# Causal attention with a mixture of experts: the rows' norm, the shared product, the down products and one addition moved to other places of a head

**Profiler page.** One profiled execution on the slowest core, in us unless ns is written; L12 is line 12 of the kernel. 1 busy time (PEld: TensorE's weight loads), 2 busy tenths in 40 slices (PEclk: granted clock), 3 DMA queues, 4 the chain that ended last, 5 costly groups with the idle time before them and its releaser, 6 DMA issues. The chain is left out here.

```text
span 1871.1 us, 49363 instructions
## 1 busy us (share of the span) xinstructions
PE 1714.5 (92%) x19153; PEld 1308.9 (70%) x19153; DVE 1371.6 (73%) x3120; ACT 1094.4 (58%) x2363; POOL 1120.0 (60%) x1007
## 2 busy tenths in 40 slices
PE   4689898989989999998889999999999899999997
PEld 3467676767666767676666667777777677777775
DVE  8677766767666676766555555688888789888885
ACT  2556564656555655565555555666666566666664
POOL 1247676768666767773322232577777677777753
PEclk8799898989998999999999999999999999999999
DMA  9366665746464545566566765688898899889976
GB/s 372 105 131 125 113 128 108 129 84 99 78 110 77 94 83 83 90 99 134 125 145 154 154 131 125 130 147 140 149 162 147 146 165 145 145 146 163 148 114 116
DMA packets 687688, 245.12 MB, mean 131 GB/s; under 512 B 638480, under 2 KB 675745, under 8 KB 686560
## 3 DMA queue, kind: packets, MB, share of 16 engines
q1 hardware_dynamic: 649792, 189.45, 57.6%
q0 software_dynamic: 18432, 33.64, 7.8%
q10 hardware_dynamic: 19232, 18.88, 3.4%
HBM read 57.11 MB, written 50.46 MB: 57 GB/s over the span
## 5 line engine op out<-in xcount | busy, mean ns | idle before, releaser
L514 POOL TENSOR_TENSOR prob<-prob 128x128 f16<-128x128 f32 (+7 forms) x512 | 654.8, 1280 | 625.4 <-ACT prob L964 616.3
L957 ACT ACTIVATE prob<-prob,nmax 128x128 f32<-128x128 f32 (+7 forms) x512 | 396.9, 775 | 561.0 <-DVE prob L1452 533.2
L811 PE MATMUL ps_s<-kT,qT 128*128 128x512 f16 (+3 forms) x2304 | 460.0, 327 | 3.5 <-DVE prob L1452 3.5
L826 PE MATMUL ps_o<-probT,vh 128*128 128x256 f16 (+1 forms) x3840 | 452.0, 274 | 1.9 <-DMA probT<-prob 1.9
L1452 DVE TENSOR_SCALAR_CACHE_REDUCE prob<-ps_s,neg_scale 128x128 f32<-128x128 f32 (+7 forms) x512 | 413.9, 810 | 20.4 <-PE ps_s L813 19.5
L826 PEld LDWEIGHTS ps_o<-probT,vh 128*128 128x128 f16 x3840 | 380.1, 102 | 68.2 <-issue 13.0
L964 ACT CAST prob<-prob 128x128 f16<-128x128 f32 (+7 forms) x512 | 341.3, 667 | 2.1
L811 PEld LDWEIGHTS ps_s<-kT,qT 128*128 128x128 f16 x2304 | 202.4, 98 | 145.3 <-DVE prob L1452 3.7
L1481 DVE SCALAR_TENSOR_TENSOR resid<-ps_y,yscale,resid 128x256 f32<-128x256 f32 x512 | 223.0, 477 | 8.8 <-PE ps_y L849 2.8
L849 PE MATMUL ps_y<-wo,oT 128*128 128x256 f16 x1536 | 210.3, 273 | 18.4 <-DVE resid L1481 10.4
L634 PEld LDWEIGHTS ps_t<-xT,wq 128*128 128x128 f16 x6144 | 203.7, 100 | 26.0 <-issue 12.6
(11 more groups left out here) (181 smaller groups left out, 1674.0 us busy)
## 6 DMA issues: line engine op xcount, KB each, us to landing
dispatched<-zeros SPq DMA_DIRECT2D x16, 512.0 KB, 14.5
probT<-prob SPq DMA_TRANSPOSE x512
ex<-dispatched ACTq DMA_DIRECT2D x16, 512.0 KB, 4.3
expert_out<-eo ACTq DMA_DIRECT2D x32, 256.0 KB, 2.7
eup<-in_L_ffn_w_up_dram SPq DMA_DIRECT2D x64, 64.0 KB, 2.9
dispatched<-xn,slot_idx POOLq DMA_INDIRECT x192
xn_columns<-xnth SPq DMA_DIRECT2D x24, 128.0 KB
got<-expert_out,slot_idx POOLq DMA_INDIRECT x192
```

What stands on the lines that cost most here:

```text
L514: pool.tensor_tensor(low_cols(j), prob_cols(j).rearrange("p (r k) -> p r k", k=P), high_cols(j), ALU.subtract).then_inc(p_low, 1)
L811: pe.matmul(s_cols(j, lo, hi), qT[:, u, a, j * P:(j + 1) * P], kT[:, u, c, lo:hi], start=(n == 0), stop=(n == 2 and hi < w))
L826: mm = pe.matmul(ps_o[:, lo:2 * P], vh[:, u, a, r * D:(r + 1) * D], probT[:, PT_AT[c] + 2 * r + s, lo:], start=(r + n == 0), stop=(r == 2 ...
L957: nc.scalar.activation(prob_cols(j), prob_cols(j), ACT.Exp, bias=nmax[:, j:j + 1], scale=-1.0, accum_out=rsum[:, i % 2, j:j + 1]).then_inc ...
```

**Timings so far.**

| | before |
|---|---|
| time, median of 3 runs | 1863.39 us (1862.64 to 1864.16) |
| the profiled execution's own time | 1872.88 us |
| its span | 1871.1 us |
| PE (TensorE matmul) busy | 1714.5 us, 92% |
| VectorE (DVE) busy | 1371.6 us, 73% |
| ScalarE (ACT) busy | 1094.4 us, 58% |
| GpSimd (POOL) busy | 1120.0 us, 60% |
| mean granted TensorE clock | 0.961 |

**Reference program.**

```python
xn = layernorm(x)
# attention: note the reshape of q, which packs 16 heads of 64 tokens into one "head" of 1024 rows
q = (xn @ Wq + bq).reshape(b, h, t, dh)
k = (xn @ Wk + bk).reshape(b, t, h, dh).transpose(0, 2, 3, 1)
v = (xn @ Wv + bv).reshape(b, t, h, dh).transpose(0, 2, 1, 3)
weights = softmax(q @ k * scale + causal_mask)
attn = (weights @ v).transpose(0, 2, 1, 3).reshape(b, t, h * dh) @ Wo + bo
# feed-forward: a shared expert and the six routed ones
y_s, g_s = split(xn @ w_shared_up)
shared = silu(g_s) * y_s @ w_shared_down
scores = sigmoid(xn @ w_gate); topk_idx = top_k(scores, 6)
x_disp = scatter(xn by expert and slot)             # a slot past 128 is dropped
g_r, v_r = split(x_disp @ w_up)
out_r = silu(g_r) * v_r @ w_down
routed = sum(out_r[expert, slot] * w)
out = x + attn + shared + routed
```

**Patch.** Four places are changed. GpSimd normalises the rows of an odd pair after softmax blocks 0 and 1 instead of 2 and 3. The shared expert's second product of the middle head of three goes into `ps_y` instead of bank 0 of `ps_t` and stands behind the scores of block 5 instead of block 4; VectorE adds it later too, and the next output projection waits for that addition. The two down products of the second group of a head, which stood on either side of the last scores, stand next to each other ahead of them, and the copies that follow move. In the heads that begin expert groups VectorE adds the second output projection before, not after, it takes the low part of the third block's values.

```diff
@@ gpsimd
-                    if even_part(i) >= NC and j in (2, 3):
-                        normalise(even_part(i), j - 2)
+                    p = even_part(i)
+                    if p >= NC and j - 2 + p % 2 * 2 in (0, 1):
+                        normalise(p, j - 2 + p % 2 * 2)
@@ project_k
-                if half == 0 and i and mid_part(i - 1) >= 0:
-                    pe.wait_ge(bd_added, mid_part(i - 1) + 1)
@@ down_project
                 elif h == 0:
                     pe.wait_ge(eu_taken, min(n + 2, NGR))
-                else:
                     pe.wait_ge(k_low, 2 * (i + 1) + 1)
@@ shared_down
                 if p % 2:
                     pe.wait_ge(k_low, 2 * (i + 1) + 1)
                 else:
-                    free_bank(i, 0)
+                    pe.wait_ge(y_added, NC * (i - 1) + 3)
                 pe.wait_ge(bh_copy, p + 1)
+                dst = ps_t[:, 0, :] if p % 2 else ps_y[:]
                 for t in range(2):
                     rows = slice(t * HS, (t + 1) * HS)
-                    mm = pe.matmul(ps_t[:, 0, t * C:(t + 1) * C], hsT[rows, :], w_sd[rows, :], start=True, stop=True)
+                    mm = pe.matmul(dst[:, t * C:(t + 1) * C], hsT[rows, :], w_sd[rows, :], start=True, stop=True)
@@ project_y
+                if c == 3 and mid_part(i + 1) >= 0:
+                    pe.wait_ge(bd_added, mid_part(i + 1) + 1)
@@ tensor: the order of a head
                     if even_part(i) >= 0 and even_part(i) % 2:
                         transpose_rows(i, even_part(i))
-                    if mid_part(i) >= 0:
-                        shared_down(i, mid_part(i))
                     if later(i) >= 0:
                         down_project(i, 2 * later(i) - 2, 0)
                         down_project(i, 2 * later(i) - 2, 1)
                     if old:
                         values(i - 1, 3)
                     scores(i, 5)
+                    if mid_part(i) >= 0:
+                        shared_down(i, mid_part(i))
...
                     scores(i, 6)
-                    if later(i) >= 0:
-                        down_project(i, 2 * later(i) - 1, 0)
                     if old:
                         project_y(i - 1, 3)
                     values(i, 0)
+                    if later(i) >= 0:
+                        down_project(i, 2 * later(i) - 1, 0)
+                        down_project(i, 2 * later(i) - 1, 1)
                     scores(i, 7)
                     if early(i) >= 0:
                         rows_to_columns(i, 2 * early(i) + 1, 1)
-                    if later(i) >= 0:
-                        down_project(i, 2 * later(i) - 1, 1)
@@ scalar: the order of a head
                     high_probs(i, 5)
+                    high_o(i, 0)
+                    softmax_exp(i, 6)
                     if later(i) >= 0:
                         first_outputs(2 * later(i) - 1)
                         store_outputs(2 * later(i) - 1, 0)
-                    high_o(i, 0)
-                    softmax_exp(i, 6)
@@ add_shared
-                V.tensor_tensor(rows, ps_t[:, 0, :], rows, ALU.add).then_inc(bd_added, 1)
+                V.tensor_tensor(rows, ps_t[:, 0, :] if p % 2 else ps_y[:], rows, ALU.add).then_inc(bd_added, 1)
@@ vector: the order of a head
                     block_max(i, 2)
                     if odd >= 0:
                         shared_hidden(odd, 0)
+                    if early(i) >= 0:
+                        add_y(i - 1, 1)
                     if old:
                         low_o(i - 1, 2)
+                    if old and early(i) < 0:
                         add_y(i - 1, 1, mixed(2))
                     block_max(i, 3)
...
-                    if mid_part(i) >= 0:
-                        add_shared(mid_part(i), NC * (i - 1) + 3)
                     if later(i) >= 0:
                         second_outputs(2 * later(i) - 2)
...
                     if more:
                         low_k(i + 1, 0)
+                    if mid_part(i) >= 0:
+                        add_shared(mid_part(i), NC * (i - 1) + 3)
                     if early(i) >= 0:
                         hidden(2 * early(i))
...
                     low_o(i, 0)
+                    if later(i) >= 0:
+                        second_outputs(2 * later(i) - 1)
                     block_max(i, 7)
                     if early(i) >= 0:
                         second_columns(2 * early(i) + 1)
-                    if later(i) >= 0:
-                        second_outputs(2 * later(i) - 1)
```

**Predicted.** The prediction took TensorE, 92% busy, to bound the kernel where the change acts; its terms summed to about 48 us, of which it took 38 after returning waits, giving 1825 us, between 1808 and 1846.

**After the run.** New time over old: 0.9757, so faster.

The changed kernel takes 1818.59 us (1813.4 to 1820.57) beside 1863.02 us (1862.37 to 1864.16) for the kernel before, both medians of four runs: a ratio of 0.9757, with a 95% interval of 0.9734 to 0.9779, or 44.4 us less.

A forecast was written before the change was run, and what follows sets the result against it.

The forecast's parts named there:

- TensorE bounds the kernel where the change acts: Around the moved pieces: PE is busy 92% of the span, so its stops and its slower pace just after count.
- VectorE's addition ahead of the low part: Expert heads: about 15 us less wait before transposes in eight heads, and another 9 us from faster query products.
- The norm two softmax blocks earlier: Six transposes waiting 3.8 us each for GpSimd: 2 us each left to win, 12 us in all.
- The bank's release: Norm transposes: the bank is free only some 1.8 us into the wait, leaving 2 us each to win.
- The shared product: Its 13.8 us of waits for low values go, new waits for additions come; half counted with some clock, 8 us.
- The paired down products: Side by side they save 1.1 us in each of eight heads; the key projection then waits for ScalarE, 4 us left.
- Some returns as waits; I take 38: Of about 48 us, some returns as waits on VectorE and ScalarE chains that PE meets sooner; 38 us remain.
- the prediction's way to the other side: Output and key projections held 3 us in each of 16 heads, clock dropping behind: 1868 us; chance of slower 0.03.

**Why the prediction was right, and which terms were not.**

The prediction was 1825 us, between 1808 and 1846, and faster at 0.92; the time fell from 1863.0 to 1818.6 us. The main cause is TensorE's clock, and the second the length of its waits. Before, TensorE stood still ahead of the transposes of the odd pairs (heads 1, 4, 7 and so on up to 22) and ahead of the shared product (heads 2, 5, 8 and so on up to 23), the clock fell to 0.50 of full speed (1.2 GHz of 2.4), and the 24 products of the fourth values block behind took 3.5 to 5.0 us instead of 2.62. The moves shorten these stops or put full work between them, and this block takes 2.62 us in all 16 heads. Of 52.3 us between the two traces 41.0 are busy time of TensorE: 29.9 in the values, which are the same products before and after, and 8.9 in the paired down products, which run side by side and owe nothing to the clock. A fairer pair of traces is the kernel before with the down products paired (1863.5 us in its profiled run) and the changed kernel, since both run the same products in the same pairs, and each execution is within 2 us of its median: there 28.1 of 43.0 us are busy time and 14.9 are waits. Shown outright: with nothing moved, and the waits in those 16 heads only filled with products that nobody reads, the kernel before took 1828.9 us, 33.2 us less, while the waits ended no sooner in most of these heads.

The Trainium skill, in the page TensorE: Matmul & The Clock Gate (Part 1), says that the throttled state is the default and that activity releases it, between two rates of 1.2 and 2.4 GHz; the traces here agree, with 0.50 behind the long stop and 1.00 behind the filled one.

Point by point, with what the prediction said first:

- "TensorE bounds the kernel where the change acts" held. It is 92% busy before and after, VectorE's and ScalarE's work is the same to 5 us, and with faster products alone, as where the waits were filled, the time fell.
- VectorE's addition ahead of the low part, in the heads that begin expert groups, was given 15 us of waits and 9 us of clock in eight heads. The waits were right: the wait of the expert rows' transposes fell from 24.2 to 9.5 us. The clock was not: it was read from one head and multiplied by eight. After the same stop of 2.3 us the value projection took 3.97 us in head 29 and 2.84 in head 30; of the seven heads with a stop of 2.3 to 2.6 us the products behind it were slow in three (29, 31 and 33). Alone this part brings 17.5 us instead of 24.
- The norm two softmax blocks earlier was given 12 us, the stop's length alone. Alone it brings 19.4. The bank's release does bound what is left, as predicted: GpSimd is no longer a releaser, and in the changed kernel the stop is 1.0 us in head 7 and 1.8 in the other five heads. The length was about right too: alone, the norm took 13.3 us off the transposes' wait, and 4.2 came back at the key projection. The step that failed is that no clock was counted behind the longest stop of these heads, although the values behind it took 5.01 us in head 7 of the trace of before.
- The shared product was given 8 us, half of its waits with some clock. Alone it brings 13.9, and by another way: its wait and the output projection's together grew by 4.2 us. What it won is clock: the values block, which stood behind the stop and took up to 5.0 us, now stands ahead of it and takes 2.62. A part of the 13.9 us lies in other heads, and why is open.
- The paired down products were given 4 us. They bring nothing that can be measured: 1861.65 us alone, ratio 0.9993 (0.9981 to 1.0005). The pair does run in the time of one, 18.7 us for 27.6, but the 8.9 us come back as 8.7 us of waits: 3.5 at the transposes of the experts' hidden rows, for VectorE's addition, 3.0 at the output projection, and 2.2 at the key projection, almost all for ScalarE's later copy. The prediction had only the last of these, and 4 us left over.
- "Some returns as waits; I take 38" of a sum of 48: 44.4 came. The waits that were foreseen are there, at the output projection (27.0 us for 18.4) and the key projection (13.4 for 4.3), but nowhere near the 3 us in each of 16 heads that the prediction's way to the other side needs; and of the key projection's 9.1 us only 2.2 are for ScalarE's copy, while 6.3 are for VectorE's low part of the normalised rows (`xnth`), which come with the earlier norm and which the prediction did not name. The clock mostly stayed up behind these waits. Two exceptions: in head 35 the hidden transpose waits 1.1 us, the first half of the query products behind it takes 2.77 us instead of 1.56, and the head is 1.6 us longer than before; in head 11 the moved shared product still waits 1.57 us, the key products behind it take 2.74 us where they take 1.46 in head 8, and the head is 1.3 us longer.

So the direction was right, and for the addition and the norm the waits too; that the sum of 48 came out close to 44.4 is in part luck: alone the parts brought 17.5, 19.4, 13.9 and nothing for 24, 12, 8 and 4, because one clock term was too large, in the expert heads, and two were missing or too small. What stays open: the three parts that help bring 19.4, 13.9 and 17.5 us alone, added up 50.8. The three together, without the pairing, brought 48.4 us, and all four 44.4. So some 2 us may be overlap, where one part holds up a clock that another would have held up too, and some 4 us may be what pairing costs; but each of these differences is no larger than the intervals of the times (3 to 4 us to either side).

**What to carry to other kernels.**

On an engine with a clock that falls, price a wait by itself plus the slower products behind it, and look for those products: a group whose mean is higher at one place of the program than at others. To learn how much of a wait is clock, fill it with products that nobody reads, and see whether the time falls though the wait ends no earlier. A stop that does not cost the clock in one head may cost it in the next, so count the slow products in all of them and do not multiply one. And before saving work on the busiest engine, ask what it will then wait for: 8.9 us of it were saved here and came back as waits.

**What the runs showed of the hardware that was not expected.**

The same stop does not always cost the clock. In the kernel before (timeline of PE, heads 29 and 30, in which experts run), a stop of 2.31 us is followed once by slow transposes (1.11 us) and once by fast ones (0.66):

```profile
943.87 1.11 PE L710 MATMUL ps_y<-ident,ex 128*128 128x128 f32 x4 [2.31 <-DVE resid L1481]
...
982.08 0.66 PE L710 MATMUL ps_y<-ident,ex 128*128 128x128 f32 x4 [2.31 <-DVE resid L1481]
982.57 2.84 PE L688 MATMUL ps_t<-wv,xT 128*128 128x128 f16 x48
```

Shorter stops can cost it too, and again not every time. In head 8, which runs the shared product (PE by stretch; PEclk is the granted clock as a share of full speed), before, stops of 0.54 and 1.80 us with 0.8 us of work between them are followed by a clock of 0.59; after, stops of 0.83 and 1.58 us with the output projection, the values and the scores between them are followed by 1.00.

```profile
core 0: us, PE busy (x) PEld busy (x) DVE busy (x) ACT busy (x) POOL busy (x), PEclk, DMA share, GB/s
...
317.92:321.92 4.00, 2.14 (x11) 1.08 (x11) 3.16 (x6) 2.29 (x5) 2.94 (x4) 1.00 0.35 82
321.92:326.06 4.14, 4.14 (x26) 3.10 (x26) 2.51 (x6) 0.92 (x2) 1.92 (x4) 0.59 0.49 98
```

```profile
302.97:308.20 5.23, 3.65 (x33) 2.81 (x30) 4.33 (x8) 3.00 (x7) 3.81 (x6) 1.00 0.68 89
308.20:312.50 4.30, 4.24 (x22) 2.06 (x22) 2.04 (x5) 3.44 (x9) 2.80 (x3) 1.00 0.43 92
```

That the work between the stops makes the difference is not shown: in the kernel before with the norm alone moved, stops of 0.82 and 1.80 us stand as close in head 20, and the values behind them run at full speed (timeline of PE):

```profile
656.88 0.82 PE L850 MATMUL ps_y<-wo,oT 128*128 128x256 f16 x6 [0.82 <-DVE resid L1482]
659.49 1.45 PE L795 MATMUL ps_t<-w_sd,hsT 64*128 64x256 f32 x4 [1.80 <-DVE vh L1446]
660.87 2.63 PE L827 MATMUL ps_o<-probT,vh 128*128 128x256 f16 x24
```

Two down products of 64 rows each, which read different halves of the rows, take 1.13 us side by side, where one of them alone takes 1.12 (each is two records in the trace). The Trainium skill, in the page TensorEngine Tiling (Array Packing), section Key Properties, says that tiles of the array work independently; the trace agrees.
